# First mixture of a two-layer image kernel: one fp32 product per image on 64 array rows in place of two fp32r products of split parts

### Which function is being tuned?

```python
x = x + _L0_conv_ref(_ln_c(x), ...)                 # gated shift of 32 channels between images
t = _to_tokens(x)                                   # (16, 3136, 64)
t = t + _L0_ffn_ref(_ln_t(t), ...)                  # first mixture
x = _from_tokens(t, x)
x = x + _L1_conv_ref(_ln_c(x), ...)                 # 3x3 convolution with weights of +1 and -1
...                                                 # second mixture, routed per image
```

```python
gate_logits = xf @ Wg + bg
top_w, top_i = jax.lax.top_k(gate_logits, 2)
top_w = jax.nn.softmax(top_w, axis=-1)
w_dense = jnp.sum(jax.nn.one_hot(top_i, E, dtype=xf.dtype) * top_w[..., None], axis=1)
for e in range(E):                                  # E = 8, W1[e] is 64 x 256, W2[e] is 256 x 64
    h = jax.nn.gelu(xf @ W1[e] + b1[e], approximate=False)
    out = out + w_dense[:, e:e + 1] * (h @ W2[e] + b2[e])
```

### Which lines change?

W1 is kept once as fp32 (`w1`), still doubled over the partitions; its split is gone from the first stage. The stage ahead of the mixture no longer splits the normalised tile: `xn2` becomes a ring of eight tiles, and SP stores it as it is (scratch XN2). The mixture loads it as it is: image 0 in partitions 0 to 63, image 1 in 64 to 127. Each up product is one fp32 product of 64 rows by 128 columns, image 0 on array rows 0 to 63, image 1 on rows 64 to 127, each into its own PSUM bank.

```diff
-    SD2 = dram("scr_split2", [NT, 2, P, TW])
+    XN2 = dram("scr_xn2", [NT, P, TW])
...
-        w1hi = sbuf(moe0, "w1hi", [P, E * H0], F32R)
-        w1lo = sbuf(moe0, "w1lo", [P, E * H0], F32R)
+        w1 = sbuf(moe0, "w1", [P, E * H0])
...
-                        if isinstance(n, int) and n == UNIT - 1:
-                            act.wait_ge(w1_in, 16)
-                            act.activation(w1hi[:], w1raw[:], ACT.Copy).then_inc(w1_hi, 1)
...
-                        if isinstance(n, int) and n == UNIT - 1:
-                            pool.wait_ge(w1_hi, 1)
-                            pool.tensor_tensor(w1lo[:], w1raw[:], w1hi[:].bitcast(F32), ALU.subtract).then_inc(w1_lo, 1)
...
-            xn = sbuf(ctx, "xn2", [P, 4, TW])
-            hi = sbuf(ctx, "hi2", [P, 4, TW], F32R)
-            lo = sbuf(ctx, "lo2", [P, 4, TW], F32R)
+            xn = sbuf(ctx, "xn2", [P, UNIT, TW])
...
-                            sp.wait_ge(hi_done, n - 6)
-                            sp.dma_start(split_rows(SD2, n - 7, 0), hi[:, (m - 7) % 4].bitcast(F32))\
-                                .then_inc(hi_stored[(m - 7) % 4], 16)
-                            sp.wait_ge(lo_done, n - 6)
-                            sp.dma_start(split_rows(SD2, n - 7, 1), lo[:, (m - 7) % 4].bitcast(F32))\
-                                .then_inc(lo_stored[(m - 7) % 4], 16)
+                            sp.wait_ge(ln.normed, n - 6)
+                            sp.dma_start(XN2[bass.ds(n - 7, 1)].rearrange("o p w -> (o p) w"), xn[:, (m - 7) % UNIT])\
+                                .then_inc(xn_stored[(m - 7) % UNIT], 16)
...
-                        if exists(n - 5):
-                            b = (m - 5) % 4
-                            pool.wait_ge(hi_done, n - 4)
-                            wait(pool, lo_stored[b], 4 * (n - 5 - b))
-                            pool.tensor_tensor(lo[:, b], xn[:, b], hi[:, b].bitcast(F32), ALU.subtract).then_inc(lo_done, 1)
...
-                        if exists(n - 4):
-                            b = m % 4
-                            act.wait_ge(ln.normed, n - 3)
-                            wait(act, hi_stored[b], 4 * (n - 4 - b))
-                            act.activation(hi[:, b], xn[:, b], ACT.Copy).then_inc(hi_done, 1)
...
-                        wait(dve, lg_ready, n - 3)
-                        wait(dve, lo_done, n - 3)
-                        ln.dve_scale(dve, n, m, xn[:, m % 4])
+                        wait(dve, lg_ready, n - 7)
+                        wait(dve, xn_stored[m % UNIT], 2 * (n - m % UNIT))
+                        ln.dve_scale(dve, n, m, xn[:, m % UNIT])
...
-            S = sbuf(ctx, "tokens", [P, 2, 2, TW], F32R)
+            S = sbuf(ctx, "tokens", [P, 2, TW])
...
-                        for part in range(2):
-                            sp.dma_start(S[C * part:C * part + C, b].bitcast(F32), split_halves(SD2, n, part))\
-                                .then_inc(tok_in[b], 16)
+                        sp.dma_start(S[:, b], XN2[bass.ds(n, 1)].rearrange("o p w -> (o p) w")).then_inc(tok_in[b], 16)
...
                         for a in range(2):
-                            o = hp[:, s % 2, a, 0:TW]
-                            pe.matmul(o, w1hi[:, s * P:(s + 1) * P], S[:, b, a, :], start=True, stop=False)
-                            mm = pe.matmul(o, w1lo[:, s * P:(s + 1) * P], S[:, b, a, :], start=False, stop=True)
+                            mm = pe.matmul(hp[:, s % 2, a, 0:TW], w1[C * a:C * a + C, s * P:(s + 1) * P],
+                                           S[C * a:C * a + C, b, :], start=True, stop=True)
```

More of the change, by code:

```diff
@@ L249, in build @@
             ln = Norm(ctx, "ln1", 4, 2)
-            w1raw = sbuf(ctx, "w1raw", [P, E * H0])
-            w1_in, w1_hi, w1_lo = (sem(ctx, "p1_" + s) for s in ("w1_in", "w1_hi", "w1_lo"))
+            w1_in = sem(ctx, "p1_w1_in")
             consts, eps_set, x_in, added = (sem(ctx, "p1_" + s) for s in ("consts", "eps", "x", "added"))
@@ L280, in _ @@
                     load(1, UNIT - 1)
-                    sp.dma_start(w1raw[:], A["w1"]).then_inc(w1_in, 16)
+                    sp.dma_start(w1[:], A["w1"]).then_inc(w1_in, 16)
                     every_tile(sp, step, UNIT, 0)
@@ L298, in _ @@
                             .then_inc(loaded, 16)
+                    sp.wait_ge(w1_in, 16)
                     for b in range(UNIT):
@@ L481, in build @@
             bg = sbuf(ctx, "b_gate", [GW, SUB * 2, E])
-            xn = sbuf(ctx, "xn2", [P, 4, TW])
-            hi = sbuf(ctx, "hi2", [P, 4, TW], F32R)
-            lo = sbuf(ctx, "lo2", [P, 4, TW], F32R)
+            xn = sbuf(ctx, "xn2", [P, UNIT, TW])
             lps = psum(ctx, "logit_psum", [P, 2, 512])
             ln = Norm(ctx, "ln2", 4, 2)
-            consts, zeroed, moved, added, hi_done, lo_done, lg_ready, lg_done = (
-                sem(ctx, "p3_" + s) for s in ("consts", "zeroed", "moved", "added", "hi", "lo", "lg_ready", "lg_done"))
+            consts, zeroed, moved, added, lg_ready, lg_done = (
+                sem(ctx, "p3_" + s) for s in ("consts", "zeroed", "moved", "added", "lg_ready", "lg_done"))
             z_in = [sem(ctx, f"p3_z{b}") for b in range(2)]
-            hi_stored = [sem(ctx, f"p3_hi_stored{b}") for b in range(4)]
-            lo_stored = [sem(ctx, f"p3_lo_stored{b}") for b in range(4)]
+            xn_stored = [sem(ctx, f"p3_xn_stored{b}") for b in range(UNIT)]
             with nc.Block() as block:
@@ L525, in _ @@
                     every_tile(sp, step, UNIT, 7)
-                    for b in range(4):
-                        sp.wait_ge(hi_stored[b], 16 * NT // 4)
-                        sp.wait_ge(lo_stored[b], 16 * NT // 4)
+                    for b in range(UNIT):
+                        sp.wait_ge(xn_stored[b], 16 * NT // UNIT)
                 @block.gpsimd
@@ L543, in step @@
                             pool.tensor_tensor(d, d, zo[:, m // 4, m % 4], ALU.subtract).then_inc(moved, 1)
-                        if exists(n - 5):
-                            b = (m - 5) % 4
-                            pool.wait_ge(hi_done, n - 4)
-                            wait(pool, lo_stored[b], 4 * (n - 5 - b))
-                            pool.tensor_tensor(lo[:, b], xn[:, b], hi[:, b].bitcast(F32), ALU.subtract).then_inc(lo_done, 1)
-                    every_tile(pool, step, UNIT, 5)
+                    every_tile(pool, step, UNIT, 0)
                 @block.tensor
@@ L559, in logits @@
                         for s in range(SUB):
-                            mm = pe.matmul(lps[0:GW, m % 2, s * 2 * E:(s + 1) * 2 * E], xn[:, m % 4, GW * s:GW * (s + 1)],
+                            mm = pe.matmul(lps[0:GW, m % 2, s * 2 * E:(s + 1) * 2 * E], xn[:, m % UNIT, GW * s:GW * (s + 1)],
                                            wg[:], start=True, stop=True)
@@ L581, in step @@
                             ln.act_seed(act, n - 2, m - 2, 1)
-                        if exists(n - 4):
-                            b = m % 4
-                            act.wait_ge(ln.normed, n - 3)
-                            wait(act, hi_stored[b], 4 * (n - 4 - b))
-                            act.activation(hi[:, b], xn[:, b], ACT.Copy).then_inc(hi_done, 1)
-                    every_tile(act, step, UNIT, 4)
+                    every_tile(act, step, UNIT, 2)
                 @block.vector
@@ L617, in step @@
                             keep_logits(n - 5, m - 5)
-                    every_tile(dve, step, UNIT, 5)
+                    every_tile(dve, step, UNIT, 5, peeled=2)
         with ExitStack() as ctx:
@@ L729, in up @@
                         if s == 0:
-                            pe.wait_ge(tok_in[b], 32 * u + 32)
+                            pe.wait_ge(tok_in[b], 16 * u + 16)
                         wait(pe, gelu_done, SN * (2 * u + b) + s - 1)
                         for a in range(2):
-                            o = hp[:, s % 2, a, 0:TW]
-                            pe.matmul(o, w1hi[:, s * P:(s + 1) * P], S[:, b, a, :], start=True, stop=False)
-                            mm = pe.matmul(o, w1lo[:, s * P:(s + 1) * P], S[:, b, a, :], start=False, stop=True)
+                            mm = pe.matmul(hp[:, s % 2, a, 0:TW], w1[C * a:C * a + C, s * P:(s + 1) * P],
+                                           S[C * a:C * a + C, b, :], start=True, stop=True)
                         mm.then_inc(up_done, 1)
```

### Where does the old version spend its time?

One profiled execution on the slowest core, in us unless ns is written; L12 is line 12 of the kernel. 1 busy time (PEld: TensorE's weight loads), 2 busy tenths in 40 slices (PEclk: granted clock), 3 DMA queues, 4 the chain that ended last, 5 costly groups with the idle time before them and its releaser, 6 DMA issues. The chain is left out here.

```text
span 2856.4 us, 40307 instructions
## 1 busy us (share of the span) xinstructions
PE 2607.2 (91%) x11180; PEld 1431.2 (50%) x11180; DVE 1506.7 (53%) x2823; ACT 1577.0 (55%) x2263; POOL 509.9 (18%) x408
## 2 busy tenths in 40 slices
PE   7966786999999999999999999999799999288897
PEld 2312444555555555555555555555377777133343
DVE  7925885444444444444444444443379998254545
ACT  6712664555555555555555555555456665266665
POOL 4413772000000000000000000000068887000000
PEclk9988998999999999999999999999899999599998
DMA  5476775334342434333343424343122323465552
GB/s 166 148 170 151 201 200 155 85 79 93 70 97 65 98 69 93 79 84 87 76 95 68 97 65 98 73 89 81 25 78 107 114 109 116 125 172 157 149 161 76
DMA packets 159531, 308.44 MB, mean 108 GB/s; under 512 B 38082, under 2 KB 151650, under 8 KB 152162
## 3 DMA queue, kind: packets, MB, share of 16 engines
q1 hardware_dynamic: 157442, 304.39, 41.4%
q10 hardware_dynamic: 2016, 3.21, 0.3%
HBM read 210.12 MB, written 97.39 MB: 108 GB/s over the span
## 5 line engine op out<-in xcount | busy, mean ns | idle before, releaser
L786 ACT ACTIVATE hidden<-hidden_psum,b 128x896 f32<-128x896 f32 x896 | 853.9, 1004 | 705.7 <-PE hidden_psum L735 705.7
L852 DVE SCALAR_TENSOR_TENSOR weighted<-y_psum,b,w_bc 128x448 f32<-128x448 f32 x448 | 306.4, 684 | 922.9 <-PE y_psum L749 909.7
L749 PE MATMUL y_psum<-hidden,w 128*64 128x448 f32 x3584 | 773.3, 552 | 1.4 <-DVE weighted L852 1.4
L734 PE MATMUL hidden_psum<-tokens,w1hi 128*128 128x448 f32 x1792 | 705.9, 394 | 13.9 <-DMA ident<-in_ident 11.1
L735 PE MATMUL hidden_psum<-tokens,w1lo 128*128 128x448 f32 x1792 | 660.4, 369 | 0.0
L734 PEld LDWEIGHTS hidden_psum<-tokens,w1hi 128*128 128x128 f32 x1792 | 336.8, 188 | 332.8 <-ACT hidden L786 294.2
L749 PEld LDWEIGHTS y_psum<-hidden,w 128*64 128x64 f32 x3584 | 217.8, 136 | 349.7 <-issue 244.0
L735 PEld LDWEIGHTS hidden_psum<-tokens,w1lo 128*128 128x128 f32 x1792 | 338.0, 189 | 24.3
L198 ACT ACTIVATE ln_r<-ln_var,eps 128x448 f32<-128x448 f32 x280 | 177.4, 634 | 226.3 <-PE ln_var L183 135.9
L158 PE MATMUL ln_xc<-X,centre 128*128 (+1 forms) x448 | 224.6, 585 | 79.0 <-DVE X L613 56.6
L1048 POOL MEMSET pad_lo<- 128x116 f32 (+1 forms) x4 | 0.8, 265 | 1590.9 <-POOLq L670 1590.9
(11 more groups left out here) (124 smaller groups left out, 2255.2 us busy)
## 6 DMA issues: line engine op xcount, KB each, us to landing
w_bc<-scr_wtok SPq DMA_DIRECT2D x112, 896.0 KB, 10.5
tokens<-scr_split SPq DMA_DIRECT2D x224, 224.0 KB, 3.6
scr_split<-hi SPq DMA_DIRECT2D x112, 224.0 KB, 2.0
scr_split<-lo SPq DMA_DIRECT2D x112, 224.0 KB, 2.0
scr_xn<-xn SPq DMA_DIRECT2D x56, 224.0 KB, 2.0
tokens_plus_y<-scr_xn SPq DMA_DIRECT2D x56, 224.0 KB, 2.7
out<-out_tile SPq DMA_DIRECT2D x56, 224.0 KB, 2.0
X<-in_x SPq DMA_DIRECT2D x6, 1792.0 KB, 7.7
```

The lines of the kernel that those rows point to most:

```text
L734: pe.matmul(o, w1hi[:, s * P:(s + 1) * P], S[:, b, a, :], start=True, stop=False)
L749: mm = pe.matmul(yp[C * a:C * a + C, e % 2, 0:TW], w2[:, e, c, :], hs[:, s % (2 * CH0), a, :], start=(c == 0), stop=(c == CH0 - 1))
L786: act.activation(hs[:, k % (2 * CH0)], hp[:, k % 2, :, 0:TW], ACT.Gelu, bias=b1[:, e, c:c + 1])\
L852: dve.scalar_tensor_tensor(out=pr[:, e % 2], in0=yp[:, e % 2, 0:TW], scalar=b2[:, e:e + 1], in1=WB[:, b, e, :], op0=ALU.add, op1=ALU.mult) ...
```

### How fast was the old version?

| | us |
|---|---|
| median of three runs | 2855.93 |
| profiled execution, its own time | 2858.54 |
| its span in the trace | 2856.4 |
| TensorE busy in the span | 2607.2 |
| VectorE busy | 1506.7 |
| ScalarE busy | 1577.0 |
| GpSimd busy | 509.9 |

### What happened to the run time?

The edit saved 3.0% of the run time.

The changed kernel takes 2768.87 us (median of four runs, 2767.77 to 2769.79), the kernel before 2855.44 in the same comparison: a ratio of 0.9696, interval 0.9679 to 0.9713. Forecast were 2764 us in a range from 2742 to 2835. The profiled execution took 2769.79 us, 88.8 less than that of before, with a span of 2767.9.

The account below looks back on a forecast made before the run. TensorE's own order bounds the first mixture (55% of the span), VectorE the stage ahead. Gains of 63 + 24 + 2.4 + 3 = 92 us from 2858.5 give 2766, forecast as 2764 us by run median, range 2742 to 2835.

Parts of the forecast that it names:

- Up halves: First mixture: fp32 products on two row halves run side by side, 1.70 us against 1.84 per group, 63 us gained.
- Stage ahead: Before the mixture: less GpSimd work beside VectorE and fewer waits, 0.42 us a tile, 24 us gained.
- company: Stage ahead: VectorE's operations run longer beside GpSimd's two per tile; removing one gives back 0.27 us a tile.
- waits: Stage ahead: VectorE's waits for GpSimd's L543, 0.155 us a tile, go since L543 no longer stands behind L548.
- the 0.53 us: Stage ahead: time VectorE loses per tile beside two GpSimd operations, if L613 is as short alone as L212; half taken away.
- First stage: Weight conversions go, so GpSimd's subtract no longer lengthens VectorE's L212 beside it: 2.4 us gained.
- Joint: Between stage ahead and mixture: two token loads fewer, 1.5 us, last store and its issue earlier, another 1.5: 3 us.
- Loads in turn: Up halves: row halves' weight loads share a path, the second product starts 0.11 us later; 2814 us, chance 0.12.
- No overlap: Up halves: row halves do not run side by side, eight records follow at 0.375 us; 3434 us, chance 0.12.
- partial overlap: Up halves: strict order, first record alone, then pairs, five rounds for four; 2932 us, chance 0.06.
- The Trainium skill's ratio for four row groups: Up halves: 3.07 times measured, not 4, puts the half at 2.15 us, 0.31 longer than before; 2966 us.
- Hidden work: ScalarE's Gelus, the eight-tile ring's new waits and the token loads during the mixture stay covered and cost nothing.

Follow-up runs that it names:

- same_rows: Changed kernel with both images' up products on array rows 0 to 63, image 1's tokens loaded there by a second transfer per tile: 3437.45 us, one run.
- split_back: Changed kernel with the tokens' split (ScalarE copy, GpSimd subtraction, their waits) back in the stage ahead, results not stored, single store and ring of eight kept: 2781.32 us.
- hilo_stores: split_back plus SP's two waits and stores per tile and the waits for their landing; ring of eight kept, mixture reads hi parts only: 2795.94 us.
- w1_split_back: Changed kernel with the weights' split (ScalarE copy, GpSimd subtraction) back in the first stage, its results unused: 2771.02 us, one run.
- images_apart: Changed kernel with both chunks of image 0 issued before both of image 1 per expert, behind one wait for the second buffer's Gelu: 2945.59 us, one run.

### Why the forecast came out

The sum was 92 us, measured 88.5 in the spans. The total is closer than its terms: the up halves were taken 9.5 us too high, the stage ahead and the joint 5.2 too low, and that these offset one another is luck. By its terms:

- **Up halves: 63 us forecast, 53.5 measured.** The mechanism is the one named, and `same_rows` shows it. The half came out at 1.70 us as worked out (0.47 + 2 x 0.375 + 0.475); the gain of a plain group is 0.135 us, of which 448 make 60.5. Two things were not in the sum. The transposes of the top-two weights, once in two tiles, had the shape of the ups; now the array changes shape behind them too. From the transposes to the next up:

```profile
937.78 0.41 PE L698 MATMUL w_psum<-ident,w_stage 112*128 112x112 f32 x2
938.13 1.77 PE L707 MATMUL hidden_psum<-tokens,w 64*128 64x448 f32 x8
```

```profile
930.83 0.41 PE L724 MATMUL w_psum<-ident,w_stage 112*128 112x112 f32 x2
931.00 0.45 PE L734 MATMUL hidden_psum<-tokens,w1hi 128*128 128x448 f32 x1
```

  0.35 us after, 0.17 before: 0.18 x 28 = 5.0 us given back. (The Trainium skill, "TensorEngine Tiling (Array Packing)", Key Properties, says that a change of tiling mode drains TensorE; the trace agrees, with these 0.18 us.) The remaining 2 us go at the start, and not in every run: in five of the eight traces with the changed mixture it is 1.4 us or more shorter than in this profile. Here 1.2 of them are seen where the first tile's downs wait for VectorE, after and before:

```profile
454.86 1.84 PE L722 MATMUL y_psum<-hidden,w 128*64 128x448 f32 x6 [2.57 <-DVE weighted L825]
```

```profile
487.89 1.35 PE L749 MATMUL y_psum<-hidden,w 128*64 128x448 f32 x6 [1.41 <-DVE weighted L852]
```

- **Stage ahead: 24 us forecast, 27.9 measured.** The terms were 0.27 us a tile for company and 0.155 for waits. Added up over the five operations of VectorE, a tile's durations went from 3.257 to 2.965 us (0.292), and the step from 3.301 to 2.828 (0.473). The 0.181 left are waits: 6.2 us in 35 tiles are 0.177. (The prediction had the step at 3.37 and forecast 2.95; its window, 290 to 450 us, reached past the last add at 444.7.) Both sizes held, one of them by luck. That half of the 0.53 us would go was a guess, and GpSimd's company is not all of it: with all of the removed arithmetic back (`split_back`) the two operations lengthen by 0.20 us a tile, and the rest of the add's length came back only with the stores and their waits. The reason given for the waits did not hold. I put them down to L543 standing behind L548 and its wait for ScalarE. `split_back` has that order and VectorE does not wait. By `hilo_stores` the wait began in SP's queue: the six gated loads behind a store that waits for the lo part. It had a row ahead of the forecast, the 17.5 us that L543 waited for the DMA, and I passed over it.
- **First stage: 2.4 us forecast.** The stage ends that much earlier (157.4 for 159.8); 1.0 of it reached the next stage's first add in this profile, about 2.3 in the mean of all traces (`w1_split_back`).
- **Joint: 3 us forecast, 4.3 measured.** The token loads take the queue 0.82 us for 2.97, which is 2.15 where 1.5 was forecast. They are also issued 1.8 us sooner behind the last logits, which I put down to the last store; no run tests that. The joint took 16.6 to 18.0 us in six other traces whose code here is that of the changed kernel or nearly so; the 4.3 is at the high end.
- **Rivals.** Loads in turn: no, the second load of a pair begins 0.007 us behind the first, not 0.11. No overlap and partial overlap: no, by the pairs at 908.04 and 908.42, and the order in the program does not matter for the pairing either (`images_apart`). The Trainium skill's ratio for four row groups, "TensorE: Matmul & The Clock Gate", Part 3 (Measured speedup vs the span model), would have given 2966 us; here a pair of row halves loses nothing to a single product, 0.375 us each at the full clock.
- **Hidden work.** ScalarE, the ring's waits and the token loads within the mixture cost nothing, as forecast; TensorE waits for none of them in the steady mixture.

### What carries over to other kernels?

When a contraction is short of the array's rows, put independent products on separate row halves with their own banks: here that bought a full fp32 product for less time than two fp32r products of split parts, and took away the work of splitting. Ask of every new array shape what other shapes stand next to it, since each change of shape costs (here 0.10 to 0.18 us). Issue the products of the row halves in turn, so that the increment that another engine waits for does not stand behind a product of the other half (here 0.42 us a group). And where a queue both loads and stores, look at what its stores wait for: a late producer there can delay loads that have nothing to do with it. Here the stored bytes alone cost nothing measurable.

### What did the runs show of the hardware?

- Row halves pair up whatever the order of issue: with two products of one half issued ahead of the other half's, the other half's first product still started 13 ns behind the first (`images_apart`).
- Increments do not follow the starts: that product's semaphore increment came 0.77 us after its own end, behind the end of the product that stands ahead of it in the program (`images_apart`; 0.02 us where the halves alternate).
- A pair of 64-row fp32 records takes 0.375 us, as a single one does (`same_rows`): at this shape the second row half was free.
- A second GpSimd operation beside VectorE lengthened L212 from 768 to 910 ns and the add not at all (745 and 680 ns); with the stores and waits of before the add grew to 907 ns as well. The same added work thus fell on different operations in different variants, so such a cost is better measured for the stage than per operation.
- At a granted clock of 0.50 (1.2 GHz), at the mixture's start, the new up half took 3.21 us (441.81 to 445.02) and the old one 3.28 (474.81 to 478.09): the gain is 0.07 us there, one group of each, against 0.135 at 2.4 GHz.
